# Multiplies of a tile of ones put into TensorE's idle stretches ahead of the expert loop

**Trace summary.** One profiled execution on the slowest core, in us unless ns is written; L12 is line 12 of the kernel. 1 busy time (PEld: TensorE's weight loads), 2 busy tenths in 40 slices (PEclk: granted clock), 3 DMA queues, 4 the chain that ended last, 5 costly groups with the idle time before them and its releaser, 6 DMA issues. The chain is left out here.

```text
span 214.3 us, 4374 instructions
## 1 busy us (share of the span) xinstructions
PE 157.0 (73%) x1119; PEld 137.4 (64%) x1119; DVE 164.5 (77%) x638; ACT 129.3 (60%) x378; POOL 118.6 (55%) x136
## 2 busy tenths in 40 slices
PE   0699953999679945089999999999999899800000
PEld 0378832879468503078999999999999899800000
DVE  0778999467895599914898999999899889960890
ACT  2346611653779677038787888888787788622510
POOL 4343495540960030677777777777777777350640
PEclk9999997599955555559999999999999999965555
DMA  6994005940122000636455564576556663104941
GB/s 200 313 278 121 0 5 143 373 172 3 50 87 60 0 0 2 205 82 193 126 179 155 151 194 150 145 185 167 148 179 160 116 189 101 39 25 141 291 118 50
DMA packets 22892, 28.38 MB, mean 132 GB/s; under 512 B 2562, under 2 KB 14955, under 8 KB 22868
## 3 DMA queue, kind: packets, MB, share of 16 engines
q1 hardware_dynamic: 20372, 22.99, 36.5%
q0 software_dynamic: 2496, 5.12, 9.2%
HBM read 23.42 MB, written 4.67 MB: 131 GB/s over the span
## 5 line engine op out<-in xcount | busy, mean ns | idle before, releaser
L446 POOL DMA_INDIRECT results<-AD,into x39 | 39.4, 1010 | 16.8 <-issue 8.5
L443 POOL DMA_INDIRECT HF<-hrows,token x39 | 38.6, 990 | 17.6 <-issue 10.7
L1157 PEld LDWEIGHTS ps<-QK,w1s 128*128 128x128 f32 x312 | 42.4, 198 | 1.7
L1157 PE MATMUL ps<-QK,w1s 128*128 128x128 f32 x312 | 42.5, 281 | 0.0
L1166 PE MATMUL ps<-w2x,QK 128*128 x312 | 41.3, 275 | 0.0
L1166 PEld LDWEIGHTS ps<-w2x,QK 128*128 128x128 f32 x312 | 38.0, 191 | 0.0
L569 ACT ACTIVATE QK<-ps 128x512 f32<-128x512 f32 x39 | 23.3, 598 | 11.4 <-PE ps L1157 11.2
L583 ACT ACTIVATE QK<-QK 128x512 f32<-128x512 f32 x39 | 24.5, 628 | 0.1
L899 DVE TENSOR_TENSOR QK<-QK 128x256 f32<-128x256 f32 x39 | 16.3, 419 | 4.9 <-ACT QK L583 4.9
L1146 PE MATMUL ps<-cst,HF 128*128 128x128 f32 x39 | 12.4, 317 | 8.3 <-DMA HF<-hrows,token 6.8
L884 DVE BATCH_NORM_STATS2 yst<-TT 128x6 f32<-128x128 f32 x39 | 11.5, 294 | 6.3 <-ACT TT L573 2.3
(11 more groups left out here) (183 smaller groups left out, 340.4 us busy)
## 6 DMA issues: line engine op xcount, KB each, us to landing
w1s<-W SPq DMA_DIRECT2D x39, 256.0 KB
QK<-results SPq DMA_DIRECT2D x8, 256.0 KB, 4.9
MB<-modrows SPq DMA_DIRECT2D x1, 1536.0 KB, 10.4
X<-x SPq DMA_DIRECT2D x4, 256.0 KB, 6.8
MB<-modrows SPq DMA_DIRECT2D x1, 1024.0 KB, 6.7
hrows<-H SPq DMA_DIRECT2D x4, 256.0 KB, 2.3
out<-xn SPq DMA_DIRECT2D x8, 128.0 KB, 1.9
cst<-const SPq DMA_DIRECT2D x1, 839.5 KB, 6.2
```

Of the source, the lines that this page charges most:

```text
L443: gp.indirect_dma_start(XG[:, t % UX, :], None, hrows, bass.IndirectOffsetOnAxis(token[:, t:t + 1], 0)).then_inc(s_xg[t % UX], 16)
L446: gp.indirect_dma_start(results, bass.IndirectOffsetOnAxis(into[:, t:t + 1], 0), yo[:, t % U, :], None).then_inc(s_res[t % U], 16)
L1157: ins = mm(ps[:, t % 2, c * P:(c + 1) * P], w1s[:, t % WS, c * P:(c + 1) * P], xT[:, t % 2, :], start=False, stop=c == FC - 1, skip_group_ ...
```

**Starting point.**

| what | value |
|---|---|
| time, median of 3 runs | 214.67 us (214.64 to 215.82) |
| profiled execution's own time | 216.19 us, of which the span of the core is 214.3 us |
| mean granted clock of TensorE | 0.837 |
| PE busy | 157.0 us (73%), 1119 instructions |
| DVE busy | 164.5 us (77%) |
| ACT busy | 129.3 us (60%) |
| POOL busy | 118.6 us (55%) |

**Reference program.**

```python
mod = (silu(c) @ wmod).reshape(8, 6, 1, -1)           # sa, ca, ga, sb, cb, gb; |ga|, |gb| held to >= 0.25
h = layernorm(x) * (1 + ca) + sa                      # x: 8 x 256 x 128
# attention
Q, K, V = proj(Wq), proj(Wk), proj(Wv)                # 16 heads of 8
corr = irfft(rfft(Q) * conj(rfft(K)))                 # along the 256 positions
w = softmax(top_k(corr, 256))                         # sorted correlations
ctx = einsum('bhti,bhij->bhtj', w, V[:, :, :8, :])
x = x + ga * (ctx @ Wo + bo)
h = layernorm(x) * (1 + cb) + sb
# experts
probs, idx = top_k(softmax(h @ Wr + br), 2); probs /= probs.sum()
u = layernorm(relu(h @ W1[e] + b1[e])) * g1[e] + be1[e]      # 128 -> 512
y = layernorm(relu(u @ W2[e] + b2[e])) * g2[e] + be2[e]      # 512 -> 128
x = x + gb * sum(gate[e] * y[e])
```

**Patch.** A new function issues n multiplies of a 128 x 128 bf16 tile of ones, broadcast to 512 columns, by that tile, into a PSUM bank that holds nothing of use at that time. It is called at eight points before the loop with n = 24, 5, 2, 2, 2, 4, 20, 24 and once more, n = 3, between the first tile's turning and the loop's first pass. At three points TensorE first waits for a semaphore (for the tile of ones and a free bank). Nobody reads or waits for the results, and no other engine's program is changed.

```diff
+            def keep_clock(n, bank):
+
+                for _ in range(n):
+                    mm(ps[:, bank, :].rearrange("p (a c) -> p a c", a=4), onesb[:, :],
+                       onesb[:, :].rearrange("p (a c) -> p a c", a=1).broadcast_to([P, 4, P]), start=True, stop=True)
+
...
             correlate(3)
+            pe.wait_ge(ready, 2)
+            pe.wait_ge(v_cp, 1)
+            keep_clock(24, 1)
             correlate(4)
...
             be1_w2(0)
             be1_w2(1)
+            pe.wait_ge(var2, 2)
+            keep_clock(5, 5)
             turn(0)
+            keep_clock(2, 5)
             logits(0)
+            keep_clock(2, 5)
             turn(1)
+            keep_clock(2, 5)
             logits(1)
+            pe.wait_ge(var2, 3)
+            keep_clock(4, 6)
             turn(2)
             turn(3)
             logits(2)
...
             column_means()
             places()
             bias_rows()
+            keep_clock(20, 7)
             slot_table()
+            keep_clock(24, 7)
...
             turn_rows(0)
+            keep_clock(3, 7)
```

**Effect.** The edit saved 2.9% of the run time.

| | before | with the change |
|---|---|---|
| time, median | 215.18 us (214.64 to 215.82, 4 runs) | 209.06 us (207.78 to 209.71, 4 runs) |
| span of the profiled execution | 214.3 us | 207.8 us |
| mean granted clock | 0.837 | 0.909 |
| PE busy | 157.0 us | 169.3 us |

The ratio is 0.9707, with a 95% interval of 0.9648 to 0.9766: 6.1 us faster. The time lies within the forecast range, 1.7 us above the forecast value.

A forecast was written before the change was run, and what follows sets the result against it. TensorE at half clock makes other engines wait ahead of the loop; with the clock high, VectorE bounds the way to the table. Terms of 2.4, 4.0 and 1.5 us give 7.9, less 0.6: 207.4 us, between 204.8 and 211.2.

The forecast's parts named there:

- First term: Last four correlations, before the attention's output: 6.70 us would be about 3.7 at full clock; 2.4 us counted, carried on whole.
- Second term: Ahead of the table: VectorE's waits for logits and places, 2.06 and 1.95 us, vanish; 4.0 us, VectorE then bounding.
- weak point: From the logits to the bias rows, without added multiplies: the clock may fall again for microseconds; 0.6 us taken off.
- Third term: Loop's start: the first two tiles save 0.87 us each, 1.5 us counted; the loop itself only moves.
- The way to a slower kernel: Clock 0.5 from 59 us on: 24 multiplies take 10.3 us, gathered rows wait 4.2; 218.9 us; slower by over 1%: 0.04.

**Why the prediction was right, and which term was mis-sized.**

The main cause of the 6.1 us: the added multiplies keep TensorE's granted clock at 1.00 (2.4 GHz) for most of the stretches in which it stood at 0.50 (1.2 GHz) in the kernel before (35 to 42 us and 59 to 96 us; with the change 64 to 78 us are left), and in three stages other engines were waiting for TensorE. That it is the clock, and not TensorE being busy at its waits, is shown by the kernel in which each added multiply contracted over one row instead of 128. It had the same places, counts and output columns, but the clock was at 0.50 from 32 to 42 us and from 60 to 107 us, and VectorE's wait for the places was 1.94 us, as in the kernel before (1.95 us). It took 222.9 us in its fastest run, against 215.2 us without any added multiplies and 209.1 us with the full ones.

Stages by the traces, each between two starts that all kernels have. The attention stage runs from TensorE's product for V to VectorE's first operation on the logits, the routing stage from there to VectorE's first operation on the table, and the loop stage from there to the sending of the last tile. "At the loop" are the blocks of 20, 24 and 3.

| kernel | attention stage, us | routing stage, us | loop stage, us | median time, us |
|---|---|---|---|---|
| before | 37.97 | 21.58 | 106.84 | 215.18 |
| the change | 35.87 | 19.44 | 104.41 | 209.06 |
| first block alone | 35.88 | 21.58 | 106.66 | 213.95 |
| all but the first block | 38.26 | 17.77 | 104.94 | 210.27 |
| eight more in the routing stage | 36.86 | 18.44 | 105.45 | 210.28 |
| without the 20 ahead of the table | 35.82 | 17.83 | 105.52 | 209.74 |
| without the 20, 24 and 3 | 35.75 | 17.83 | 106.82 | 211.98 |
| one row instead of 128 | 40.15 | 26.66 | 110.99 | 226.82 (fastest 222.87) |

- **First term, the last four correlations at full clock: 2.4 us forecast, 2.1 us measured.** Right. They run in two parts of 1.99 us instead of 6.70 us in a row, with VectorE's small copies between them as forecast. VectorE's waits for them, twice 1.49 us before, came down to one of 1.14 us. With the first block alone the attention stage shrank by 2.1 us and the routing stage kept its 21.58 us, so the gain is carried on whole.
- **Second term, VectorE's waits for the logits and the places: 4.0 us forecast, 2.1 us in the trace of the change.** This is the mis-sized term. The wait for the logits, 2.06 us, went. The one for the places went from 1.95 to 1.51 us only, as the clock fell to 0.50 near 64.3 us and the column means ahead of the places took 3.59 us. For the same reason the 20 multiplies ahead of the table took 7.03 us, and VectorE waited 0.49 us for the table, where the forecast had VectorE bounding that way. The prediction named this fall of the clock as its weak point but took only 0.6 us for it. In the profiled execution it cost about 1.6 us: the stage took 19.44 us, against 17.77 us in the kernel with all but the first block, where the clock held to 68 us and the same 20 multiplies delayed nothing, and 17.83 us in the two kernels without them, where it held to 66.5 and 67.2 us. There the stage gained 3.8 us, close to the forecast 4.0; 0.34 us of the wait for the places stay.
- **When the clock falls differs between executions, and this term hangs on it.** The kernel without the 20 has the same program as the change up to the bias rows behind the places, and still its clock fell 2.2 us later. The profiled execution of the change was its slowest (209.71 us) and had the lowest mean granted clock, 0.909; the three others (207.78 to 209.25 us) had 0.915 or 0.916. An estimate from these means and a span of 207 us: the others spent 2.5 to 3 us less at 0.50. This suggests that in them the clock fell later than in the trace shown, but no trace shows in which stage they differ.
- **Third term, the loop's start: 1.5 us forecast, 2.0 us measured, and 2.4 us in the loop stage of the change.** Right in kind, too small. From the first gathered tile's turning to the fourth tile's first products TensorE took 10.09 us before, and 8.07, 8.12 and 8.06 us in the three kernels with all the blocks at the loop: that is the clock's part, 2.0 us. The forecast counted the first layer's products of two tiles as 1.92 against 1.05 us each, and those of the second tile took only 1.61 us in the kernel before. But the bias products ahead of them (0.63 against 0.38 us) and the turnings (0.45 against 0.30 us) ran at half clock too. The rest is how soon the first gathered rows were there. TensorE took them up 6.07 us after VectorE's first operation on the table before, and 5.80, 6.23 and 6.71 us after it in the three kernels, whose loop stages gained 2.4, 1.9 and 1.4 us. Without the 20, 24 and 3 multiplies the loop stage was 106.82 us, that of the kernel before, and the whole gain of this term was gone.
- **The sum.** In the traces 2.1 + 2.1 + 2.4 = 6.7 us (from unrounded stages), in the medians 6.1 us, against 7.3 us forecast. The second term, less the 0.6 us taken off for the fall of the clock, was 1.3 us too large and the third 0.9 us too small, so that they cancel in part; of the latter some 0.3 us are the first rows, there after 5.80 instead of 6.07 us. That part of the agreement with the forecast is luck.
- **The way to a slower kernel** (the clock stays low and the 24 multiplies ahead of the loop overrun their gap by 4.2 us) did not occur with full multiplies but is real: with one-row multiplies these 24 took 10.42 us, where 10.3 us had been forecast, and the loop stage was 4.2 us longer than before.
- **No worth of the 20 multiplies ahead of the table shows in the time.** Without them the ratio was 0.9716 (0.9639 to 0.9793), against 0.9707 (0.9648 to 0.9766) with them. They take the 24 behind them from 7.55 to 5.34 us, which lets TensorE take up the first gathered rows 0.4 to 1.4 us sooner, but delayed the table by 0.49 us where the clock fell early.

The length of an added multiply follows from the blocks of 24, 5.34 us long at full clock and 10.42 us at half clock: with 0.38 us for the last one, (5.34 - 0.38) / 23 = 0.216 us from start to start at full clock, and with 0.63 us, (10.42 - 0.63) / 23 = 0.426 us at half clock (the durations of the loop's bias product of the same 512 columns at either clock). The Trainium skill, "TensorE: Matmul & The Clock Gate", section "Wait — 56ns, not 53.3ns?", gives 215.7 ns at full and 426.7 ns at half clock for 512 columns; the traces agree.

**What to carry to other kernels.**

Look at the granted clock by stage, not at its mean: a low clock costs only where another engine's wait ends on TensorE, and it is priced by that wait and not by TensorE's longer run. Idle gaps ahead of such a stage can be filled with full 128-row multiplies into a free bank, but count the block at half clock against its gap as well, since a clock that has fallen doubles the filling (5.34 to 10.42 us for 24) and turns it into a delay. Products over three rows or one did not bring the clock back here even when they kept TensorE busy: 3.78 us in a row of the former and 10.42 us of the latter ran at 0.50 to their end. And one trace per kernel is not enough where a stage hangs on when the clock falls: compare the mean granted clock of the other runs with that of the profiled one.

**What the runs showed of the hardware that was not expected.**

**The point at which the clock falls varies between executions.** With the same instructions and nearly the same starts, the clock fell between 64.0 and 64.5 us in the trace of the change and between 67.0 and 67.5 us in that of the kernel without the blocks of 20, 24 and 3 at the loop. First the change, then that kernel:

```profile
64.00:64.50 0.50, 0.50 (x2) 0.33 (x3) 0.47 (x5) 0.50 (x3) 0.00 (x0) 0.77 0.00 0
```

```profile
66.50:67.00 0.50, 0.37 (x12) 0.27 (x9) 0.47 (x8) 0.50 (x3) 0.00 (x0) 1.00 0.00 0
67.00:67.50 0.50, 0.00 (x0) 0.00 (x1) 0.47 (x6) 0.50 (x3) 0.00 (x0) 0.64 0.00 0
```

The Trainium skill, "TensorE: Matmul & The Clock Gate", section "What's actually happening", says that the chip's watch on the activity runs freely, without being reset at the kernel's start, and that this is why the point of the change varies from run to run. These traces agree that the point varies, here by 2.9 us (64.3 to 67.2 us); that the free running is the cause, they don't show.

**A VectorE instruction of 0.16 us took 0.74 us in two of eight traces, as long as the GpSimd product beside it, and the attention stage was 1.0 us longer.** In all eight traces this instruction starts 0.67 or 0.68 us after GpSimd's first product of the stage, and still it comes out two ways: 0.16 us in six of them and 0.74 us in two. First the change, then the kernel with eight more multiplies in the routing stage; each time this instruction and the next of its kind on VectorE:

```profile
52.49 0.16 DVE L750 SCALAR_TENSOR_TENSOR nmr<-mv,rs 128x4 f32<-128x4 f32 x1
55.16 0.28 DVE L750 SCALAR_TENSOR_TENSOR nmr<-mv,rs 128x4 f32<-128x4 f32 x1
```

```profile
53.07 0.74 DVE L750 SCALAR_TENSOR_TENSOR nmr<-mv,rs 128x4 f32<-128x4 f32 x1
56.31 0.69 DVE L750 SCALAR_TENSOR_TENSOR nmr<-mv,rs 128x4 f32<-128x4 f32 x1
```

In the second kernel GpSimd's second product began at 53.07 us, at the same time as the VectorE instruction, and took 0.72 us; it ended at 53.79 us, the VectorE instruction at 53.81 us. ScalarE waited for it, and with the next instruction of the kind the longer times, 0.58 + 0.41 us, are the 1.0 us by which the attention stage was longer there than with the change. The kernel with all but the first block shows the same 0.74 and 0.69 us, which is why its attention stage was 0.3 us longer than that of the kernel before although its correlations took 5.94 us instead of 6.70. The Trainium skill, "SBUF — State Buffer", section "SBUF: two separate sides", says that a VectorE operation with two SBUF inputs and a GpSimd operation that reads SBUF take a shared pair of ports in turn, each for its whole length. These ends fit that; why the same start gives one length or the other is open, and no run here took GpSimd's product away to test it.
